# Second tile's query, key and value weights read as float32 from their inputs, and copied to bfloat16 afterwards

**Profiler page.** How to read it: one execution, slowest core, us unless ns; L and a number is a source line. 1 busy time by engine, 2 the same in 40 slices (tenths; PEclk the granted TensorE clock), 3 DMA queues, 4 the chain that set the end, 5 groups by cost and what they waited for, 6 DMA issues and landing times.

```text
span 3870.4 us, 63023 instructions; the slowest of 8 cores (3852.8 to 3870.4 us)
## 1 busy us (share of the span) xinstructions
PE 3403.0 (88%) x20951; PEld 1717.1 (44%) x21175; DVE 1787.1 (46%) x3780; ACT 1611.0 (42%) x2865; POOL 369.1 (10%) x559
## 2 busy tenths in 40 slices
PE   1056788999999999999999999999999999999799
PEld 0024434554445444554445444544445444544344
DVE  5625416662276406661275406661366406651343
ACT  3545436551365316451365316451464317541222
POOL 0100002000010002000110002000110002000100
PEclk9987899999999999999999999999999999999899
DMA  7898695875541474245531565145531565145224
GB/s 232 240 237 163 184 258 143 156 137 185 164 121 50 106 242 129 75 88 184 165 112 53 120 226 140 61 93 181 165 113 50 139 211 143 53 95 189 77 67 108
DMA packets 306016, 546.99 MB, mean 141 GB/s; under 512 B 224489, under 2 KB 224651, under 8 KB 273642
## 3 DMA queue, kind: packets, MB, share of 16 engines
q0 software_dynamic: 62384, 343.25, 31.1%
q1 hardware_dynamic: 242170, 182.92, 18.1%
q10 hardware_dynamic: 1152, 16.78, 1.5%
HBM read 490.26 MB, written 57.93 MB: 142 GB/s over the span
## 4 chain that ended last, share of the span: by engine, by line
PE 64%; DVE 11%; DMA 7%; DVEq 6%; issue 5%; ACT 4%; ACTq 2%; POOL 0%; SPq 0%; POOLq 0%
PE psD L1379 21%; PE psD L1620 13%; PE psD L1808 6%; PE psD L850 5%; PE psX L1824 3%; PE psY L1824 3%; DVE z L1693 2%; PE psD L879 2%; DMA dqb<-w_d 2%; DMA wsl<-w_g 1%; DMA wsl<-w_u 1%; PE psD L1525 1%; PE psD L1034 1%; DVEq L1282 1%; PE psX L246 1%
## 5 line engine op out<-in xcount | busy, mean ns | idle before, releaser
L1620 PE MATMUL psD<-ringq,yqf 128*128 128x512 fp8e4 x3984 | 969.1, 379 | 33.7 <-ACT tslc L1671 20.8
L1620 PEld LDWEIGHTS psD<-ringq,yqf 128*128 128x128 bf16 x3984 | 371.0, 98 | 378.8 <-issue 63.4
L1379 PE MATMUL psD<-ff,ring 128*128 128x512 bf16 x2008 | 461.1, 379 | 2.1
L850 PE MATMUL psD<-h,ring 128*128 128x512 bf16 x1472 | 357.0, 388 | 28.6 <-DMA ring<-w_v 19.1
L1391 ACT ACTIVATE hid<-psD,b1b 128x512 bf16<-128x512 f32 x128 | 87.8, 686 | 663.2 <-PE psD L1379 663.1
L1379 PEld LDWEIGHTS psD<-ff,ring 128*128 128x128 bf16 x2048 | 200.6, 98 | 242.1 <-issue 0.8
L1693 DVE SCALAR_TENSOR_TENSOR z<-psD,ystat,tslc 128x512 bf16<-128x512 f32 x256 | 191.8, 749 | 158.7 <-PE psD L1620 91.7
L1671 ACT ACTIVATE tslc<-psD,ystat 128x512 bf16<-128x512 f32 x256 | 175.6, 686 | 188.6 <-PE psD L1620 155.9
L1379 PE MATMUL psD<-h,ring 128*128 128x512 bf16 x976 | 242.0, 384 | 3.5 <-DVE do_feat L264 1.0
L1379 PE MATMUL psD<-do_feat,ring 128*128 128x512 bf16 x1024 | 241.9, 379 | 0.0
L850 PEld LDWEIGHTS psD<-h,ring 128*128 128x128 bf16 x1536 | 143.3, 99 | 215.7 <-issue 70.3
(11 more groups left out here) (324 smaller groups left out, 5202.5 us busy)
## 6 DMA issues: line engine op xcount, KB each, us to landing
ring<-s_wf POOLq DMA_DIRECT2D x117, 1024.0 KB, 7.0
x<-x SPq DMA_DIRECT2D x16, 2048.0 KB, 12.7
ringq<-s_wg POOLq DMA_DIRECT2D x64, 512.0 KB, 4.0
ringq<-s_wu POOLq DMA_DIRECT2D x64, 512.0 KB, 4.0
ringq<-s_wd POOLq DMA_DIRECT2D x64, 512.0 KB, 4.0
wsl<-w_g SPq DMA_DIRECT2D x8, 2048.0 KB, 32.7
wsl<-w_u ACTq DMA_DIRECT2D x8, 2048.0 KB, 31.9
dsb<-w_d SPq DMA_DIRECT2D x16, 1024.0 KB, 22.8
```

What stands on the lines that cost most here:

```text
L850: i = e.matmul(ps[b][:, :], sl[:, k * 512 + (m % 4) * 128:k * 512 + (m % 4) * 128 + 128], h[:, k * 512:(k + 1) * 512], start=(k == 0), sto ...
L1379: i = e.matmul(ps[b][:, :], chunk(sl, k), part(k), start=(k == 0), stop=(k == 31))
L1620: i = e.matmul(ps[b][:, :], yqf[it % 2][:, k * 512 + t2 * 128:k * 512 + t2 * 128 + 128], sl[:, k * 512:(k + 1) * 512], start=(k == 0), sto ...
```

**Old kernel.**

- median of 3 runs: 3880.95 us (3875.3 to 3882.26)
- the profiled execution's own time: 3871.96 us
- its span on the slowest core (core 0): 3870.4 us (cores 3852.8 to 3870.4)
- TensorE busy: 3403.0 us, 88% of the span
- VectorE, ScalarE, GpSimd busy: 1787.1, 1611.0, 369.1 us
- granted TensorE clock, core 0: 0.979 of full speed
- HBM read and written: 490.26 MB, 57.93 MB

**Reference program.**

```python
x = x + attn(layernorm(x)); x = x + ffn(layernorm(x))
# attn, with W_q, W_k, W_v of 1024 x 1024 float32:
q = silu(causal_dwconv(h @ W_q, conv_w_q))
k = silu(causal_dwconv(h @ W_k, conv_w_k))
v = silu(causal_dwconv(h @ W_v, conv_w_v))
delta_out = delta_rule_chunkwise(q, k, v, beta)
fir_s, fir_l = causal_dwconv(v, fir_short_w), causal_dwconv(v, fir_long_w)
hid = gelu(concat([h, fir_s, fir_l, delta_out]) @ W_fuse1 + b_fuse1)
o = rmsnorm(mix of fir_s, fir_l, delta_out, v by softmax(hid @ W_fuse2 + b_fuse2))
attn = o @ W_o
# ffn, with w_gate, w_up, w_down rounded to -1, 0, 1:
ffn = bitlinear(silu(bitlinear(y, w_gate)) * bitlinear(y, w_up), w_down)
```

**Change tried.** The six stores and all waits for them are gone. In pass 0 the query, key and value loads read the float32 inputs too. Their bfloat16 copies are made by `pool_cast`, ahead of those of the output weights; as there are 19 copies left in place of 13, one follows every counted load of pass 0.

```diff
-    "cast": (2, 16), "back": (6, 16), "wq_in": (8, 16), ...
+    "cast": (2, 16), "wq_in": (8, 16), ...
     casts = ([("f1", u) for u in EARLY] + [("f1", u) for u in range(16) if u not in EARLY]
-             + [("o", u) for u in range(2)])
-    BACK = [(key, u) for key in "kqv" for u in range(2)]
+             + [(key, u) for key in "kqvo" for u in range(2)])
     def ring_direct(it, key, u):
-        return (it, key) in ((-1, "q"), (-1, "k"), (-1, "v"), (0, "o")) or (it == 0 and key == "f1" and u not in EARLY)
+        if it == 0:
+            return key in ("q", "k", "v", "o") or key == "f1" and u not in EARLY
+        return it == -1 and key in ("q", "k", "v")
-    def sp_back(e, w, i):
-        key, u = BACK[i]
-        n = ring_pos[-1, key, u]
-        w.wait_ge(*s["ring"].at(n))
-        e.dma_start(slot(s_w[key], u), ring[n % NR][:, :]).then_inc(*s["back"].mark(key, u, slot=i))
     def sp_d_sums(e, w):
...
-        for i in range(3):
-            sp_back(e, w, i)
         for h in range(NH):
-            if h in (4, 5, 6):
-                sp_back(e, w, h - 1)
...
     def run_pool(e):
...
-            if n >= NR and ring_all[n - NR] in [(-1, k, v) for k, v in BACK]:
-                w.wait_ge(*s["back"].at(*ring_all[n - NR][1:]))
-            if it == 0 and (key, u) in BACK:
-                w.wait_ge(*s["back"].at(key, u))
...
-            if it == 0 and late % 3 and done < len(casts):
+            if it == 0 and late and done < len(casts):
                 pool_cast(e, w, done)
                 done += 1
```

More of the change, by code:

```diff
@@ L93 @@
     "const": (1, 16), "constg": (2, 16), "pre_pe": (1, 1), "pre_dve": (1, 1), "pre_act": (1, 1), "pre_dma": (1, 1),
-    "cast": (2, 16), "back": (6, 16), "wq_in": (8, 16), "wq_out": (4, 16), "wq_absA": (1, 1), "wq_mag": (1, 1), "wq_q": (1, 1),
+    "cast": (2, 16), "wq_in": (8, 16), "wq_out": (4, 16), "wq_absA": (1, 1), "wq_mag": (1, 1), "wq_q": (1, 1),
     "ds_in": (4, 16), "ds_v": (1, 1), "ds_a": (1, 1), "ds_sum": (1, 1), "ds_sc": (1, 1), "onesd": (1, 16),
```

**Effect.** The edit cost 1.3% of the run time.

The changed kernel took 3933.78 us (median of 4 runs) against 3880.43 us before: 1.0132 times the time of before, 95% interval 1.0113 to 1.0152, slower by some 51 us. The prediction was 3873 us, in a range of 3859 to 3889. The profiled execution took 3933.53 us.

What follows compares the result with a forecast made beforehand. It took TensorE's waits for store-held loads to bound the first tile, and TensorE, busy 92.5 of 100 us, the gate and up stage. Terms: -17 + 5 + 3 + 1 = -8 us, giving 3873 us, range 3859 to 3889.

Steps and rivals of the forecast that it cites:

- The first tile: First tile's projections: without the six stores holding ring slots they end about 17 us earlier, and this reaches the end.
- 2 to 4 us: First tile's projections: waits expected to stay, as a slot takes about 10 us and a direct load 12.6 to 15.
- The second tile: Second tile's projections: six loads read float32, twice the bytes; about 5 us for query and value, 3 us for key loads.
- the 5 us: Second tile's projections: query and value loads come 1 to 3 us late each, about 5 us in all.
- the 3 us: Second tile's key loads, going out while the down weights' loads fill the DMA engines: an estimated 3 us more.
- The gate and up stage: Second tile's gate and up: six more copies, one with each ring load; TensorE waits for no weights; 1 us allowed.
- The way to the other side: Gate and up: ring loads fall behind TensorE, 2 us over 16 loads, 32 us, ending near 3904 us; slower 0.18.

**Why the prediction was wrong.**

The main cause of the measured outcome: the six new copies, put among pass 0's gate, up and down loads one after every load. They filled the 16 DMA engines (the share of GpSimd's queue in 680 to 860 us of core 0 went from 69.2% to 94.7%, and allowing four copies in flight in place of two moved no more bytes), the gate and up weights landed 24 us after their issue in place of 9, and TensorE, which before had hardly waited for them, waited 24.6 us on core 0 (11.2 + 10.3 + 3.1) and 56.6 us on core 6 (28.0 + 21.6 + 7.0). That stage grew by 44.3 us in the mean of the cores. With the six copies taken out and the old pace kept the kernel took 3864.74 us; with all of them made at the old pace, the last two output copies in the next pass, 3896.21 us; with one at every load 3933.78 us. With the six moved to the next pass's gate loads it took 3873.8 us, 0.9959 times the time of before (0.9912 to 1.0006).

Point by point:

- **The first tile was said to gain 17 us** by dropping the stores that held the ring slots. Right: fuse1 began 14.9 us earlier in the mean of the cores (21.3 us on core 0), and 17.7 us earlier in the kernel without the six copies. 6.3 us of wait for a query load stayed where 2 to 4 us were expected.
- **The second tile was said to lose 5 + 3 us** by reading twice the bytes: 5 us as TensorE would wait for query and value loads, 3 us as the key loads meet the down weights' loads. The size was about right: 11.8 us in the changed kernel, 7.9 us when this was changed alone, 6.8 us without the six copies. But the 5 us were right by luck: TensorE's waits for these loads in the changed kernel came to 0.9 us on one core and to nothing on seven. The loss was where the 3 us were put: on core 0 the last of the down weights' loads took 23.45 us in place of 16.22, and 22.33 when the reads alone were changed.
- **The gate and up stage was allowed 1 us. This is the step that failed.** Its reasoning was that TensorE was busy 92.5 of 100 us and waited for no weights, and that GpSimd waited 8 to 10 us for TensorE at most loads, so there was slack. But that slack was GpSimd's own, and GpSimd was not what a further copy had to fit in. The DMA engines were, and the row read for this, a share of 0.89 in 660 to 760 us, gave no ground to expect that six more copies would fit. The rates show it: after, on core 0, copies went out at 759.00 and 838.26 us with seven steps between, 11.3 us for a copy and a load, with the engines full; before, loads went out at 740.94 and 815.93 us with seven steps, 10.7 us, the rate at which TensorE wants them. A load with a copy takes longer than its turn. With two copies to three loads the third turn makes it good (the loads landed after 7.5 us at that pace with the same copies); with one at each load nothing does, and what is behind stays behind. The difference of 0.6 us over 19 copies is an estimated 12 us, so the rate alone is not the whole loss.
- **The way to the other side was named and priced too low and too unlikely**: loads fall behind by 2 us each, ending near 3904 us, with 0.18 for slower. The ring loads did fall behind TensorE, but what it gave as the reason, GpSimd's wait for the last copy but one, was the lesser part (tested below). The last copies also went out among the down loads and the transposes: on core 6 the four `do_feat` transposes took 57.45 us in place of 10.44 (on core 0 40.84 in place of 10.97; 10.3 to 10.7 on both cores in the kernels with the six copies taken out or moved), and TensorE waited 21.6 us for one down load. The estimate, sixteen gate and up loads at 2 us, left out this end. Core 3 lost 8.9 us and core 6 79.2 us, and the slowest sets the time.
- **Clock was lost too, where TensorE stood idle.** The granted clock of core 0 in 780 to 860 us was 0.91 in the mean against 1.00 before, the level of 2.4 GHz; in 820 to 840 us, where TensorE was busy only 13.05 of 20 us, it was 0.84. The gate and up matmuls of core 0 in 680 to 860 us took 395 ns each where they had taken 381, and 381 without the six copies.

The Trainium skill, "DMA: Bandwidth & Descriptors", section "Issuing engines are not separate DMA queues", states that DMAs issued by different engines run on the same 16 DMA engines and interleave. The transposes of SyncE's queue, slower beside GpSimd's copies (57.45 us in place of 10.44), agree with it.

Whether it was GpSimd's wait for a copy, ahead of the ring loads in its order, was tested: with four copies in flight in place of two, GpSimd waited for TensorE again (140.3 us), but the gate loads landed after 34.8 us in place of 23.8, the queue's share was the same 94.7%, and the kernel took 3919.76 us, 1.0103 times the time of before. So the wait is worth at most about 14 us in the medians, which the intervals do not tell from nothing (1.0061 to 1.0145 against 1.0113 to 1.0152), and the full engines the greater part. The Trainium skill, "DMA: Bandwidth & Descriptors", section "Two DMAs through the same engine are not ordered", states that descriptors start in order within one queue of a DMA engine; the load that lands later when more copies are ahead of it in GpSimd's queue (34.8 against 23.8 us) agrees.

What the 51 us come to, by the ratios to the kernel before (0.9965, 1.0036, 1.0132): the first two tiles -14 us, six more copies at the old pace +28 us, the denser pace +37 us. The denser pace alone, in the kernel before with its 13 copies, cost only some 10 us: pace and number work together. Of the 28 us only 10 fell in pass 0's gate, up and down stage (289.1 against 278.9 us).

Not settled: at the old pace the kernel also lost about 15 us after pass 0 (2795.2 us, against 2780.6 without the six copies), of which TensorE's waits for pass 1's first loads show 2 to 5. On cores 1, 2 and 7 a further wait of 7.6 to 10 us for a fuse1 load fell between 1870 and 1900 us, after the transposes of the next tile's input had gone out; no copies were left by then, and no run isolates it. How much of core 6's excess over core 0 is due to the slowed transposes was not tried either.

**What to carry to other kernels.**

Background copies that share the DMA engines with loads that arrive just in time have to be judged by the DMA engines' rate, not by the idle time of the engine that issues them: add the time of one load and one copy, and compare it with the consumer's time for one load. When the sum is above, the loads fall further behind with each turn; here it was 11.3 us against 10.7. A pace that leaves a turn free kept the lag in that stage small here (10 us in place of 44), and moving the copies to a stretch where GpSimd's queue had a share of 21.6% made them all but free. Taking a store off the path that refills a ring is worth its wait only if its work goes somewhere with room.

**What the runs showed of the hardware that was not expected.**

- The same bytes moved at two DMA shares: on core 0 in 780 to 860 us 138 GB/s at a share of 0.75 and 137 GB/s at 0.99. The share is time that packets took, not room left by bytes.
- Copies from HBM to HBM with conversion, one with each ring load, went with transposes of SyncE's queue that took 40.7 us on core 6, in the median from issue to landing; the four together took 57.45 us, where they had taken 10.44 on the same core before.
- More copies in flight did not move more: on core 0 94.7%, and 24.23 MB in 180 us with two and 24.14 with four.
